# Dense attention: projections in five passes of 128 rows in place of six of 96

## The edit

The 192 rows are cut into 128 and 64. In the weights (`Wm`) and the input (`xs`), tiles 0 and 1 hold the high and low parts of rows 0 to 127, and the 64 rest rows fill tiles 2 and 3: two of the three partial products of the rest lie above each other in one matmul of 128 rows, and the third shares a matmul with the bias rows (high at row 64, low at row 96; the other rows of this tile are zero). So a product is five matmuls, listed in `PASSES` as (input tile, weight tile). To fill the tiles, the rest rows of weights and input are loaded twice, the split on VectorE and GpSimd is done in more instructions, and the stage before copies and stores each batch in two pieces. The waits count accordingly.

```diff
-                        pe.wait_ge(s_xT, b)
-                        for k in range(KC):
+                        pe.wait_ge(s_xT, b * 2)
+                        for k, n in enumerate((P, D - P)):
                             for t in range(TB):
-                                m = pe.transpose(ps_t[0:KP, u, k, t * P:(t + 1) * P], y[:, u, t, k * KP:(k + 1) * KP],
+                                m = pe.transpose(ps_t[0:n, u, k, t * P:(t + 1) * P], y[:, u, t, k * P:k * P + n],
...
-                        act.activation(xT[:, u], ps_t[0:KP, u], ACT.Copy).then_inc(s_xT, 1)
-                        act.wait_ge(s_xT, b + 1)
-                        act.dma_start(xT_d[b], xT[:, u]).then_inc(s_out[u], 16)
+                        act.wait_ge(s_out[u], i * 32)
+                        for k, n in enumerate((P, D - P)):
+                            act.activation(xT[0:n, u, k], ps_t[0:n, u, k], ACT.Copy).then_inc(s_xT, 1)
+                        act.wait_ge(s_xT, b * 2 + 2)
+                        for k, n in enumerate((P, D - P)):
+                            act.dma_start(xT_d[b, k * P:k * P + n], xT[0:n, u, k]).then_inc(s_out[u], 16)
...
-    XROWS = (KP + 1, KP)
+    TAIL = D - P
+    PASSES = ((0, 0), (1, 0), (0, 1), (2, 2), (3, 3))
...
-        Wh, Wl = (st.sb(n, [KP + 1, KC, 3 * INNER], F32R) for n in ("Wh", "Wl"))
-        xT = st.sb("xT", [KP, 2, KC, S])
-        xh, xl = (st.sb(n, [KP + 1, 2, KC, S], F32R) for n in ("xh", "xl"))
+        Wm = st.sb("Wm", [P, 4, 3 * INNER], F32R)
+        xT = st.sb("xT", [P, 2, 2, S])
+        xs = st.sb("xs", [P, 2, 4, S], F32R)
...
                 def load(b):
                     if b >= 2:
-                        sp.wait_ge(s_xs, 2 * (b - 1))
-                    sp.dma_start(xT[:, b % 2], xT_d[b]).then_inc(s_x[b % 2], 16)
+                        sp.wait_ge(s_xs, 5 * (b - 1))
+                    u = b % 2
+                    sp.dma_start(xT[:, u, 0], xT_d[b, 0:P]).then_inc(s_x[u], 16)
+                    sp.dma_start(xT[0:TAIL, u, 1], xT_d[b, P:D]).then_inc(s_x[u], 16)
+                    sp.dma_start(xT[TAIL:P, u, 1], xT_d[b, P:D]).then_inc(s_x[u], 16)
...
-                sp.dma_start(W[0:KP], w_d).then_inc(s_w, 16)
-                sp.dma_start(W[KP:KP + 1, 0, :], qkv_bias.unsqueeze(0)).then_inc(s_w, 16)
+                sp.dma_start(W[:, 0], w_d[0:P]).then_inc(s_w, 16)
+                sp.dma_start(W[0:TAIL, 1], w_d[P:D]).then_inc(s_w, 16)
+                sp.dma_start(W[TAIL:P, 1], w_d[P:D]).then_inc(s_w, 16)
+                sp.dma_start(W[64:65, 2], qkv_bias.unsqueeze(0)).then_inc(s_w, 16)
+                sp.dma_start(W[96:97, 2], qkv_bias.unsqueeze(0)).then_inc(s_w, 16)
...
-                    pool.tensor_copy(xh[0:KP, u], xT[:, u]).then_inc(s_xs, 1)
-                    pool.wait_ge(s_xs, 2 * b + 1)
-                    pool.tensor_tensor(xl[0:KP, u], xT[:, u], xh[0:KP, u].bitcast(F32), ALU.subtract).then_inc(s_xs, 1)
+                    else:
+                        pool.wait_ge(s_one, 5)
+                    pool.tensor_copy(xs[:, u, 0], xT[:, u, 0]).then_inc(s_xs, 1)
+                    pool.tensor_copy(xs[:, u, 2], xT[:, u, 1]).then_inc(s_xs, 1)
+                    pool.wait_ge(s_xs, 5 * b + 2)
+                    pool.tensor_tensor(xs[:, u, 1], xT[:, u, 0], xs[:, u, 0].bitcast(F32), ALU.subtract).then_inc(s_xs, 1)
+                    pool.wait_ge(s_xs, 5 * b + 3)
+                    pool.tensor_copy(xs[0:TAIL, u, 3], xT[0:TAIL, u, 1]).then_inc(s_xs, 1)
+                    pool.wait_ge(s_xs, 5 * b + 4)
+                    pool.tensor_tensor(xs[TAIL:P, u, 2], xT[TAIL:P, u, 1], xs[TAIL:P, u, 2].bitcast(F32),
+                                       ALU.subtract).then_inc(s_xs, 1)
+                    pool.wait_ge(s_xs, 5 * b + 5)
...
                 def product(out, cols, u, s_done):
 
 
-                    for k in range(KC):
-                        rows = XROWS[k]
-                        pe.matmul(out, Wh[0:rows, k, cols], xh[0:rows, u, k, :], start=(k == 0), stop=False)
-                        pe.matmul(out, Wh[0:KP, k, cols], xl[0:KP, u, k, :], start=False, stop=False)
-                        m = pe.matmul(out, Wl[0:rows, k, cols], xh[0:rows, u, k, :], start=False, stop=(k == KC - 1))
+                    for n, (i, k) in enumerate(PASSES):
+                        m = pe.matmul(out, Wm[:, k, cols], xs[:, u, i, :], start=(n == 0), stop=(n == len(PASSES) - 1))
                     m.then_inc(s_done, 1)
...
                     cols = slice(2 * INNER + half * wide, 2 * INNER + (half + 1) * wide)
                     tok = slice(t * P, (t + 1) * P)
                     u = b % 2
-                    for k in range(KC):
-                        rows = XROWS[k]
-                        pe.matmul(out, xh[0:rows, u, k, tok], Wh[0:rows, k, cols], start=(k == 0), stop=False)
-                        pe.matmul(out, xl[0:KP, u, k, tok], Wh[0:KP, k, cols], start=False, stop=False)
-                        m = pe.matmul(out, xh[0:rows, u, k, tok], Wl[0:rows, k, cols], start=False, stop=(k == KC - 1))
+                    for n, (i, k) in enumerate(PASSES):
+                        m = pe.matmul(out, xs[:, u, i, tok], Wm[:, k, cols], start=(n == 0), stop=(n == len(PASSES) - 1))
                     m.then_inc(s_v, 1)
...
+                c.link(dve.memset(xs[TAIL:P, :, 3].bitcast(F32), 0.0))
+                c.link(dve.memset(xs[64:65, :, 3].bitcast(F32), 1.0))
+                dve.memset(xs[96:97, :, 3].bitcast(F32), 1.0).then_inc(s_one, 1)
+                c.link(dve.memset(Wm[TAIL:P, 3].bitcast(F32), 0.0))
+                dve.wait_ge(s_w, 80)
+                parts = ((slice(0, INNER), DH ** -0.5), (slice(INNER, 3 * INNER), 1.0))
+                for part, factor in parts:
+                    for rows, to, k in ((slice(0, P), 0, 0), (slice(0, P), 2, 1), (slice(64, 65), 3, 2), (slice(96, 97), 3, 2)):
+                        dve.tensor_scalar(Wm[rows, to, part], W[rows, k, part], factor, None, ALU.mult).then_inc(s_wh, 1)
+                for i, (part, factor) in enumerate(parts):
+                    dve.wait_ge(s_wh, 4 * (i + 1))
+                    for rows, to, hi, k in ((slice(0, P), 1, 0, 0), (slice(0, TAIL), 3, 2, 1), (slice(96, 97), 3, 3, 2)):
+                        dve.scalar_tensor_tensor(Wm[rows, to, part], W[rows, k, part], factor,
+                                                 Wm[rows, hi, part].bitcast(F32), ALU.mult, ALU.subtract).then_inc(s_wl, 1)
```

More of the change, by code:

```diff
@@ L355, in _ @@
                         act.wait_ge(s_t, b + 1)
-                        act.wait_ge(s_out[u], i * 16)
-                        act.activation(xT[:, u], ps_t[0:KP, u], ACT.Copy).then_inc(s_xT, 1)
-                        act.wait_ge(s_xT, b + 1)
-                        act.dma_start(xT_d[b], xT[:, u]).then_inc(s_out[u], 16)
+                        act.wait_ge(s_out[u], i * 32)
[4 more added lines that the diff above has]
+                            act.dma_start(xT_d[b, k * P:k * P + n], xT[0:n, u, k]).then_inc(s_out[u], 16)
                 for u in range(2):
-                    act.wait_ge(s_out[u], B // 2 * 16)
+                    act.wait_ge(s_out[u], B // 2 * 32)
 def sparse_attention_stage(nc, A, name, xT_d, w_d, scale_d, att_d, thr_d, sparsity):
@@ L947, in dense_attention_stage @@
         h = st.sb("h", [P, 2, TB, D])
-        W = prob[0:KP + 1].rearrange("p a h t s -> p (a h t s)")[:, 0:KC * 3 * INNER].rearrange("p (k n) -> p k n", k=KC)
+        W = prob[:].rearrange("p a h t s -> p (a h t s)")[:, 0:3 * 3 * INNER].rearrange("p (k n) -> p k n", k=3)
         ps_p, ps_m, ps_s, ps_o = (st.ps(n, [P, 2, S]) for n in ("ps_p", "ps_m", "ps_s", "ps_o"))
@@ L1016, in _ @@
             def _(pool):
-                pool.memset(xh[KP:KP + 1].bitcast(F32), 1.0).then_inc(s_one, 1)
                 def split_x(b):
                     u = b % 2
-                    pool.wait_ge(s_x[u], 16 * (b // 2 + 1))
+                    pool.wait_ge(s_x[u], 48 * (b // 2 + 1))
                     if b >= 2:
                         pool.wait_ge(s_k, NPAIR * (b - 1))
-                    pool.tensor_copy(xh[0:KP, u], xT[:, u]).then_inc(s_xs, 1)
-                    pool.wait_ge(s_xs, 2 * b + 1)
-                    pool.tensor_tensor(xl[0:KP, u], xT[:, u], xh[0:KP, u].bitcast(F32), ALU.subtract).then_inc(s_xs, 1)
+                    else:
[10 more added lines that the diff above has]
+                    pool.wait_ge(s_xs, 5 * b + 5)
                 def add_bias(b):
@@ L1063, in product @@
                 def product(out, cols, u, s_done):
-                    for k in range(KC):
-                        rows = XROWS[k]
-                        pe.matmul(out, Wh[0:rows, k, cols], xh[0:rows, u, k, :], start=(k == 0), stop=False)
-                        pe.matmul(out, Wh[0:KP, k, cols], xl[0:KP, u, k, :], start=False, stop=False)
-                        m = pe.matmul(out, Wl[0:rows, k, cols], xh[0:rows, u, k, :], start=False, stop=(k == KC - 1))
```

(14 more changed lines are left out.)

## The program it belongs to

```python
qkv = einsum('bnd,od->bno', x, qkv_w) + qkv_b        # d = 192, o = 2304
q, k, v = split(qkv, 3)                              # 12 heads of 64 each
attn = softmax(einsum('bhnd,bhmd->bhnm', q, k) / sqrt(64))
out = einsum('bhnm,bhmd->bhnd', attn, v)
out = einsum('bnk,ok->bno', out, proj_w) + proj_b    # added to h
```

## The kernel as it stood

| | us |
|---|---|
| median of 3 runs | 4570.19 |
| lowest, highest | 4560.44, 4574.15 |
| the profiled execution, its time | 4546.58 |
| its span | 4544.8 |
| TensorE busy (share of the span) | 3447.9 (76%) |
| VectorE busy | 2600.7 (57%) |
| ScalarE busy | 1774.1 (39%) |
| GpSimd busy | 1614.6 (36%) |

### One profiled run, no edit

One profiled execution on the slowest core, in us unless ns is written; L12 is line 12 of the kernel. 1 busy time (PEld: TensorE's weight loads), 2 busy tenths in 40 slices (PEclk: granted clock), 3 DMA queues, 4 the chain that ended last, 5 costly groups with the idle time before them and its releaser, 6 DMA issues. The chain is left out here.

```text
span 4544.8 us, 59854 instructions
## 1 busy us (share of the span) xinstructions
PE 3447.9 (76%) x19578; PEld 2767.2 (61%) x19578; DVE 2600.7 (57%) x6482; ACT 1774.1 (39%) x3727; POOL 1614.6 (36%) x2676
## 2 busy tenths in 40 slices
PE   3420899999994253996999499999995956796795
PEld 2310687777773252885888355555554856796694
DVE  5677478888895466444343456666663267326221
ACT  3577367777785410221222133333330321332221
POOL 5866112333322102442110235555452234546223
PEclk8665898888895685886999699999996965895897
DMA  4101000000000242001220300000003410761443
GB/s 100 50 22 40 9 19 19 19 16 18 19 15 15 101 146 74 15 15 56 63 63 18 95 4 12 12 12 14 12 8 114 127 46 20 203 198 54 138 138 91
DMA packets 308906, 250.68 MB, mean 55 GB/s; under 512 B 135447, under 2 KB 272427, under 8 KB 308203
## 3 DMA queue, kind: packets, MB, share of 16 engines
q1 hardware_dynamic: 248848, 186.38, 14.9%
q10 hardware_dynamic: 49008, 38.54, 2.8%
q0 software_dynamic: 10752, 22.03, 1.8%
HBM read 168.55 MB, written 77.91 MB: 54 GB/s over the span
## 5 line engine op out<-in xcount | busy, mean ns | idle before, releaser
L743 ACT ACTIVATE l0a_junk<-l0a_ax,l0a_mid 128x768 bf16<-128x768 f32 x480 | 444.1, 926 | 169.9 <-POOLq L44 169.5
L661 PEld LDWEIGHTS l0a_ps_o<-l0a_v,l0a_prob 128*128 128x128 f32 x3072 | 418.3, 214 | 25.4 <-issue 16.7
L661 PE MATMUL l0a_ps_o<-l0a_v,l0a_prob 128*128 128x65 f32 x3072 | 417.1, 295 | 0.0
L1273 ACT ACTIVATE l2a_prob<-l2a_ps_s 128x512 f32<-128x512 f32 x384 | 208.5, 595 | 412.6 <-PE l2a_ps_s L1160 412.6
L1046 POOL TENSOR_TENSOR l2a_total<-l2a_total,l2a_prob 128x512 f32<-128x512 f32 x192 | 240.8, 1278 | 161.2 <-ACT l2a_prob L1273 161.2
L1321 DVE TENSOR_REDUCE l2a_nmax<-l2a_ps_m 128x1 fp32r<-128x512 f32 x384 | 243.5, 676 | 93.7 <-PE l2a_ps_m L1139 92.7
L802 DVE TENSOR_REDUCE l0a_nmax<-l0a_ps_m 128x1 fp32r<-128x512 f32 x384 | 246.6, 684 | 73.9 <-PE l0a_ps_m L629 71.2
L728 ACT ACTIVATE l0a_prob<-l0a_ps_s 128x512 f32<-128x512 f32 x384 | 204.5, 582 | 124.6 <-PE l0a_ps_s L650 124.3
L1046 POOL TENSOR_TENSOR l2a_total<-l2a_prob 128x512 f32<-128x512 f32 x96 | 121.2, 1282 | 246.6 <-ACT l2a_prob L1273 246.6
L1172 PE MATMUL l2a_ps_o<-l2a_prob,l2a_v 128*64 128x512 f32 x768 | 206.5, 617 | 1.3 <-DVE l2a_att L1337 1.0
L839 DVE TENSOR_SCALAR_CACHE_REDUCE l0a_junk<-l0a_ax,l0a_mid 128x768 bf16<-128x768 f32 x192 | 193.3, 1007 | 3.8 <-DVE l0a_smax L825 1.0
(11 more groups left out here) (705 smaller groups left out, 9780.4 us busy)
## 6 DMA issues: line engine op xcount, KB each, us to landing
l0o_a<-d_l0a_att SPq DMA_DIRECT2D x11, 1536.0 KB, 7.7
l3m_w<-in_L_attn_W_dram SPq DMA_DIRECT2D x24, 576.0 KB, 3.9
d_l0a_att<-l0a_o SPq DMA_DIRECT2D x8, 1536.0 KB, 5.7
l3m_w<-in_L_attn_W_dram SPq DMA_DIRECT2D x24, 384.0 KB, 4.1
l3m_w<-in_L_attn_W_dram SPq DMA_DIRECT2D x48, 192.0 KB, 4.7
l4m_w<-in_L_ffn_wo_dram SPq DMA_DIRECT2D x16, 576.0 KB, 3.9
l0a_shift<-l0a_nmax SPq DMA_DIRECT2D x384, 0.5 KB, 2.0
d_l_xs<-l1f_zeros ACTq DMA_DIRECT2D x1, 6144.0 KB, 20.9
```

The costliest lines, as they stand in the source:

```text
L661: m = pe.matmul(ps_o[:, head, t * V1:(t + 1) * V1], prob[:, j % 2, head, k, t * P:(t + 1) * P], v[:, b % 2, k, 2 * n + head, :], start=(k ...
L743: act.activation(junk[:, t], ax[:, b % 2, t, :], ACT.Sign, bias=mid[:, t:t + 1], scale=-1.0, accum_out=cnt[:, t:t + 1]).then_inc(s_ca, 1)
L1273: act.activation(prob[:, j % 2, head, t, :], ps_s[:, head], ACT.Exp).then_inc(s_p, 1)
```

## Timing with the edit

Run time stayed within half a per cent, down by 0.49%.

The kernel became a little faster. The changed kernel took 4526.61 us (median of 20 runs, 4502.24 to 4536.51), the kernel before 4544.86 us in 20 runs (4523.35 to 4574.15). The ratio worked out from all these runs is 0.9951 with a 95% interval of 0.9934 to 0.9968, which is 22 us less (0.0049 x 4545), between 15 and 30; the two medians alone differ by 18.3 us. Of the earlier three runs the median was 4570.19; those runs are among the 20 and lie at their upper end.

A forecast was written before the change was run, and what follows sets the result against it. The prediction took TensorE to bound the attention stage; 160 matmuls fewer save 33.5 us and a longer start and stage before cost 10 us, so 4570 - 33.5 + 10 = 4546 us, range 4532 to 4560.

The forecast's parts named there:

- TensorE sets the pace, and matmuls taken from it come off in full: Attention stage: TensorE is busy 99.98 of 100 us, so one matmul less per product saves 33.5 us almost in full.
- A pass over 128 rows costs what one over 96 costs: Query, key and value products: taller passes cost no more, as rows show no difference between 97 and 96.
- The high parts: eight instructions instead of four, +2.7 us: Start of the attention stage, VectorE: forming the weights' high parts goes from 2.76 to about 5.5 us.
- The low parts: six instead of four, +4.1 us: Start of the attention stage, VectorE: forming the weights' low parts goes from 8.13 to about 12.2 us.
- More bytes to load, +2 us: Start of the attention stage: weight rows from 128 on load twice, a third more bytes before VectorE starts, +2 us.
- The stage before, +1 us: End of the stage before attention: two copies and two stores for each batch add perhaps 1 us.
- a forecast of +10: Start of the attention stage: high and low parts +7 us, loading +2 us, the stage before +1 us, together +10 us.
- The way to the other side, new waits for maxima and exponentials: Attention stage: TensorE waits, two thirds of the saving idle, start costs 15 us, about 4574 us; slower has chance 0.03.
- the longer split on GpSimd: Attention stage, later batches: splitting them on GpSimd falls into its idle half; no cost was added.
- The sum: 4570 - 33.5 + 10 = 4546 us: Whole kernel: base 4570, less 33.5 us of matmuls, plus 10 us, gives 4546 us, range 4532 to 4560.

## Looking back

### Why the prediction was right about the change and wrong about the time

The main cause is shown: each of the 160 projection products has one matmul less on a TensorE that had no idle time to hide it. With five passes the stretch from the first projection to the last output projection takes 791.4 us; with a sixth pass of 128 rows (over zeros) put back into each product it took 824.3 us, and the kernel as a whole was no longer ahead of the kernel before (4554.43 against 4545.29 us); the kernel before took 825.9 us for the stretch. Against this stands the start of the stage, where TensorE waits for VectorE to prepare the weights. It is 10.8 us longer, and the net is 23.7 us less in the stage (851.5 to 827.8 us) and 22 us less in the kernel (ratio 0.9951).

- *TensorE sets the pace, and matmuls taken from it come off in full.* Right. It was forecast as 33.5 us; the stretch became 34.5 us shorter, with TensorE busy for 99.98 of 100 us before and after.
- *A pass over 128 rows costs what one over 96 costs.* Right: the products became shorter by 0.24 us of 1.60 (query, key) and 0.18 us of 1.25 (value), one matmul each.
- *The high parts: eight instructions instead of four, +2.7 us.* Mis-sized: they went from 2.76 to 7.98 us, +5.2 us. The number of instructions was right, and an instruction on a single row of the bias cost as much as one on 128 rows. What was not foreseen is that those of 1536 columns took longer. The groups of the changed kernel in its start, by shape (busy us, mean ns, idle before):

```profile
L1369 DVE TENSOR_SCALAR l2a_Wm<-l2a_prob 1x1536 fp32r<-1x1536 f32 x2 | 3.2, 1576 | 0.1
...
L1369 DVE TENSOR_SCALAR l2a_Wm<-l2a_prob 128x1536 fp32r<-128x1536 f32 x2 | 2.5, 1307 | 0.0
...
L1369 DVE TENSOR_SCALAR l2a_Wm<-l2a_prob 1x768 fp32r<-1x768 f32 x2 | 1.1, 554 | 0.1
L1369 DVE TENSOR_SCALAR l2a_Wm<-l2a_prob 128x768 fp32r<-128x768 f32 x2 | 1.0, 557 | 3.7 <-DMA l2a_prob<-in_L_attn_qkv_b_dram 3.7
```

  And of the kernel before, the low parts and one high part:

```profile
L1360 DVE SCALAR_TENSOR_TENSOR l2a_Wl<-l2a_prob,l2a_Wh 96x1536 fp32r<-96x1536 f32 x1 | 3.9, 3885 | 0.0
...
L1360 DVE SCALAR_TENSOR_TENSOR l2a_Wl<-l2a_prob,l2a_Wh 96x768 fp32r<-96x768 f32 x1 | 1.8, 1786 | 0.0
...
L1360 DVE SCALAR_TENSOR_TENSOR l2a_Wl<-l2a_prob,l2a_Wh 97x1536 fp32r<-97x1536 f32 x1 | 1.7, 1748 | 0.0
...
L1355 DVE TENSOR_SCALAR l2a_Wh<-l2a_prob 97x1536 fp32r<-97x1536 f32 x1 | 1.0, 953 | 0.0
...
L1360 DVE SCALAR_TENSOR_TENSOR l2a_Wl<-l2a_prob,l2a_Wh 97x768 fp32r<-97x768 f32 x1 | 0.9, 947 | 0.0
```

  The four of 768 columns were over when GpSimd's first copy began (2608.33 us) and took 0.56 us each. The four of 1536 columns ran beside GpSimd's work and took 1.31 and 1.58 us in the mean, against 0.95 us in the kernel before. That GpSimd slowed them is not shown: only its work beside the low parts was held back in a run, and in the kernel before the last high part ran beside GpSimd's first copy and still took 0.95 us, while the copy took 4.48.
- *The low parts: six instead of four, +4.1 us.* Measured +4.4 us, 8.13 to 12.56, and luck has a part in it. The forecast scaled a row that held contention already. The faster of each pair in these rows took 0.95 us (768 columns) and 1.75 us (1536), and so did five of the six once GpSimd was held back. By these figures four would take 5.4 us and six 8.1, so an estimate is that 2.7 of the 8.13 us and 4.5 of the 12.56 us were slowing. With GpSimd's work behind its first split held back the six took 8.99 us and the stage 3.1 us less.
- *More bytes to load, +2 us.* Measured +1.1 us (the wait for the weights went from 10.2 to 11.3 us). *The stage before, +1 us:* nothing, 48.2 and 48.1 us; ScalarE, which makes the copies, is busy there for about 8 us in both kernels and has room for the second copy of each batch. So the start came out at +10.8 us against a forecast of +10 partly by luck, as the terms missed in both directions.
- *The way to the other side, new waits for maxima and exponentials.* It did not come: TensorE's idle time in the stretch was 16.7 us and is 17.7 us. Nor did the longer split on GpSimd hold TensorE up, as forecast: GpSimd is busy for 400.9 of the 791.4 us.
- *The sum: 4570 - 33.5 + 10 = 4546 us.* The difference of 24 us lies inside the measured 15 to 30; the step that failed is the number that it was taken from. The median of three runs, 4570.19 us, was used as the time of the kernel before, and over 20 runs it is 4544.86 us. The profiled execution of 4546.58 us stood beside it in the table and said that the three runs could lie 24 us high, as much as the whole effect. The measured 4526.61 us is therefore below the range of 4532 to 4560, whose 28 us were also narrower than the spread of the kernel before alone (4523.35 to 4574.15); starting from the median of 20 runs, 4545 - 24 = 4521 us would have been within 6 us. What made those three runs long is not shown, since no clock was kept for them.

### What to carry to other kernels

Where TensorE is full, count matmuls: a contraction of 192 rows with three partial products is 4.5 arrays' worth of work, and five passes with the remainders stacked took 1.36 us where six had taken 1.60 us. The price of the stacking is paid on the engines that prepare the operands, at a point where TensorE waits; there a VectorE instruction on one row cost as much as one on 128 (0.55 and 0.56 us for 768 columns), and work of GpSimd that can wait is better held back (a start of 28.7 us instead of 32.2). Keep the number of rows the same within a product, or put the short pass next to other short ones: leaving 128 rows and coming back cost 0.37 us here. And when the effect is half a per cent, forecast a difference, and give the total a range that covers the spread of the base.

### What the runs showed of the hardware

- A matmul of 64 rows and 512 columns between matmuls of 128 rows made a product take 1.97 us; a full one in its place made it 1.59 us. Directly behind other 64-row matmuls the short one cost 0.23 us, as much as a full one among other full ones.
- Six instructions of VectorE with two SBUF inputs (three of 768, three of 1536 columns) took 12.56 us beside GpSimd and 8.99 us when most of GpSimd's work was held back, though each engine worked on its own tensors.
- An instruction of VectorE with one input took 554 ns on one row of 768 columns and 557 ns on 128 rows.
- Among 20 executions of one program the one with the lowest mean granted clock (0.819) had a span of 4534.7 us and the one with the highest (0.827) 4501.6 us.
